# A decoder with five mixing layers: tanh gates, a group norm by power on GpSimd, copies and norms on two engines, and another order of quads

### Which function is being tuned?

```python
x = ln(x + causal_attention(x))                       # 16 heads of 8
x = ln(x + cross_attention(x, ctx, ctx, g, mask))     # softmax(q k / sqrt(8) + mask) * g, 16 heads
x = ln(x + base(x) + 2 * top2_of_8_lora_experts(x))
x = ln(x + W2(memory_filter(W1 x + b1)) + b2)         # causal filter of 40 taps
# retention: q, k rotated and scaled (xpos), decay mask per head, no softmax
ret = (q @ k.T * decay) @ v                           # q from x; k and v from ctx
ret = (ret - mean(ret)) / sqrt(var(ret) + 1e-5)       # group norm over the 8 features of a head
x = ln(x + (ret * silu(x @ g_w.T + g_b)) @ out_w.T + out_b)
# feed-forward net, 512 hidden
h = silu(w1(x) * s1) * (w2(x) * s2)
h = gelu(h1(h) * sh1)                                 # exact gelu
h = gelu(h2(h) * sh2)
x = ln(x + w3(h) * s3)
```

### Which lines change?

- Quads: `STEPS` puts the first retention pair ahead of the last pair of the cross attention, and A1 pairs earlier between A0 pairs. All lists of `ORDER` are new.
- Copies: of the 32 `copy` units of A0 nine go from VectorE to ScalarE.
- Norms: of the 24 `apply` operations (two 128x128 tensor_scalar each) nine go from GpSimd to VectorE: 1.1, 1.2, 2.3, 3.3, 4.0, 4.1, 5.1, 5.2 and 5.3 (sublayer.pair).
- Masks: the two conversions of the mask go from VectorE to the head of GpSimd's list.
- Gates: silu(u) becomes u/2 * (1 + tanh(u/2)). In the net ScalarE makes the tanh and VectorE does two multiplications instead of one; in retention ScalarE makes a biased copy and the tanh, and GpSimd adds and multiplies.
- Group norm of retention: the square goes from VectorE to GpSimd. The mean square is made with tokens on the partitions and the 16 heads in the columns (128x32 for a pair instead of 128x256); GpSimd raises it to the power -0.5 and spreads it over the head's 8 features; a transpose (`rgT`) brings it back, and VectorE multiplies. The square root on ScalarE and the reciprocal on VectorE fall away.
- The sum of `X` and the bias goes into `Z` instead of a buffer of its own; the keys of A1 have a buffer of their own, so that the load of `wh` waits for other operations.

```diff
-STEPS = [(A0, 0), (A0, 1), (A0, 2), (A1, 0), (A0, 3), (A1, 1), (A1, 2), (A1, 3), (RET, 0), (RET, 1), (RET, 2), (RET, 3)]
+STEPS = [(A0, 0), (A0, 1), (A1, 0), (A0, 2), (A1, 1), (A0, 3), (A1, 2), (RET, 0), (A1, 3), (RET, 1), (RET, 2), (RET, 3)]
...
 ORDER "ACT" (a part)
+        "exp.6.2 rT.4 copy.6.0 exp.6.3 rT.5 exp.7.0 exp.7.1 xT.0.1 exp.7.2 projQ1.1 copy.6.3 exp.7.3 xT.1.0 rT.6 "
...
 ORDER "DVE" (a part)
-        "decay.17.2 gate.3 grab.16 decay.17.3 decay.18.0 memY.2 grab.17 rstd.3.2 square.0 decay.18.1 experts.3 "
-        "decay.18.2 rstd.2.3 spread.0 decay.18.3 projQ4.2 decay.19.0 decay.19.1 projP.3 retY.0 decay.19.2 rstd.4.0 "
-        "dft.3 grab.18 decay.19.3 projV.2.1 decay.20.0 decay.20.1 decay.20.2 ff.0.0.0 memY.3 rstd.3.3 ff.0.0.1 "
+        "copy.17.1 copy.17.2 recip.17 dft.2 rg.0 outT.16 copy.17.3 retY.0 rstd.4.0 y.16 apply.4.0 outT.17 memY.2 y.17 "
+        "rstd.1.3 ff.0.0.0 ff.0.0.1 ff.0.0.2 ff.0.0.3 rstd.3.2 decay.18.0 decay.18.1 route.3 decay.18.2 gate.3 "
+        "decay.18.3 decay.19.0 decay.19.1 projQ4.2 experts.3 rstd.2.3 decay.19.2 apply.2.3 decay.19.3 projP.3 dft.3 "
...
 ORDER "POOL" (its head)
-        "xb.-1.0 xb.-1.1 vpad.0 bd.0.2 vpad.1 bd.0.3 recip.0 vpad.2 recip.1 recip.2 recip.3 bd.1.0 vpad.3 vpad.4 "
+        "masks xb.-1.0 vpad.0 recip.0 xb.-1.1 vpad.1 bd.0.2 recip.1 rstd.0.0 vpad.2 apply.0.0 bd.1.0 vpad.3 bd.1.1 "
...
 GpSimd
+                elif kind == "masks":
+                    pool.wait_ge(ld["maskI"], 16)
+                    pool.tensor_scalar(maskHi[:, :, :], maskI[:, :, :], -1.0, MASK_HI, ALU.add, ALU.mult)
+                    pool.tensor_scalar(maskLo[:, :, :], maskI[:, :, :], -1.0, MASK_LO, ALU.add, ALU.mult).then_inc(masks, 1)
                 elif kind == "square":
...
+                    pool.tensor_tensor(sq[:, :], cen[:, j % 2, :], cen[:, j % 2, :], ALU.mult).then_inc(cen_ready, 1)
+                elif kind == "cs":
+                    j, = arg
                     pool.wait_ge(silu_ready, j + 1)
+                    pool.tensor_scalar(tanhs[:, j % 2, :], tanhs[:, j % 2, :], 1.0, 1.0, ALU.add, ALU.mult).then_inc(gate1_ready, 1)
...
+                    pool.tensor_tensor(pair(silu, j), tanhs[:, j % 2, :], pair(silu, j), ALU.mult).then_inc(gate2_ready, 1)
...
                     pool.tensor_tensor(cs[:, j % 2, :], cen[:, j % 2, :], pair(silu, j), ALU.mult).then_inc(cs_ready, 1)
+                elif kind == "root":
...
+                    pool.tensor_tensor(rs[:, :, :].rearrange("p e h -> p (e h)"), vs[:, j % 2, :], mhalf[:, :].broadcast_to([128, 2 * H]),
+                                       ALU.pow).then_inc(rs_ready, 1)
...
+                    for e in range(2):
+                        last = pool.tensor_copy(rsx[:, e, :, :], inner(rs[:, e, :], DH))
+                    last.then_inc(rsx_ready, 1)
...
 ScalarE
+                act.copy(weightsT[:, unit_no(n, i) % RING, :, :], bank.rearrange("p (h q) -> p h q", h=HG)).then_inc(wT["ACT"], 1)
...
-                    act.activation(pair(silu, j), bank[:, 0:2 * S], ACT.Silu, bias=col("gb")).then_inc(silu_ready, 1)
...
-                    act.activation(sd[:, :], bank[:, 0:2 * S], ACT.Sqrt, bias=epsc[:, :]).then_inc(sd_ready, 1)
...
+                    act.activation(pair(silu, j), bank[:, 0:2 * S], ACT.Identity, bias=col("gb"))
+                    act.activation(tanhs[:, j % 2, :], bank[:, 0:2 * S], ACT.Tanh, bias=halves[:, 0:1], scale=0.5).then_inc(silu_ready, 1)
...
-                        act.activation(gateA[:, m % 2, :], bank[:, 0:2 * S], ACT.Silu, scale=col("s1", m)).then_inc(gateA_ready, 1)
+                        act.activation(gateA[:, m % 2, :], bank[:, 0:2 * S], ACT.Tanh, scale=halves[:, 1 + m:2 + m]).then_inc(gateA_ready, 1)
...
 VectorE
-                    link(dve.reciprocal(rsd[:, :], sd[:, :]))
...
-                    dve.tensor_tensor(rg[:, :], cs[:, j % 2, :], rsd[:, :], ALU.mult).then_inc(rg_ready, 1)
...
+                    dve.tensor_scalar(vs[:, j % 2, :], bank[:, 0:2 * H], EPS, 4.0, ALU.add, ALU.mult).then_inc(spread_ready, 1)
...
+                    dve.tensor_tensor(rg[:, :], bank[:, 0:2 * S], cs[:, j % 2, :], ALU.mult).then_inc(rg_ready, 1)
...
+                    for b in (2 * j, 2 * j + 1):
+                        last = dve.tensor_scalar(X[:, b, :], Z[:, b, :], nmean[:, m, b:b + 1], rstd[:, m, b:b + 1], ALU.add, ALU.mult)
+                    last.then_inc(x_ready["DVE"], 1)
...
-                    dve.scalar_tensor_tensor(hid[0][:, j % 2, m, :], bank[:, 2 * S:4 * S], col("s2", m),
-                                             gateA[:, m % 2, :], ALU.mult, ALU.mult).then_inc(hid_ready[0], 1)
+                    dve.scalar_tensor_tensor(gated1[:, :], gateA[:, m % 2, :], 1.0, bank[:, 0:2 * S],
+                                             ALU.add, ALU.mult).then_inc(gated1_ready, 1)
...
+                    dve.scalar_tensor_tensor(hid[0][:, j % 2, m, :], bank[:, 2 * S:4 * S], halves[:, 1 + KT + m:2 + KT + m],
+                                             gated1[:, :], ALU.mult, ALU.mult).then_inc(hid_ready[0], 1)
...
 TensorE
-                    pe.matmul(bank[:, 0:2 * S], mats[:, 0, :], sq[:, :], start=True, stop=True).then_inc(done, 1)
+                    for e in range(2):
+                        last = pe.matmul(bank[:, H * e:H * (e + 1)], sq[:, S * e:S * (e + 1)], mats[:, 0, 0:128:DH], start=True, stop=True)
+                    last.then_inc(done, 1)
+                elif kind == "rgT":
...
+                    for e in range(2):
+                        last = pe.transpose(bank[:, S * e:S * (e + 1)], rsx[:, e, :, :].rearrange("p h d -> p (h d)"), ident[:, :])
+                    last.then_inc(done, 1)
```

More of the change, by code:

```diff
@@ L61 @@
     "PE": (
[21 rows of a table removed]
[22 rows of a table added]
     ),
     "ACT": (
[13 rows of a table removed]
[14 rows of a table added]
     ),
     "DVE": (
[26 rows of a table removed]
[26 rows of a table added]
     ),
     "POOL": (
[10 rows of a table removed]
[10 rows of a table added]
     ),
     "SP": (
-        "apply.5.0 apply.5.1 apply.5.2 apply.5.3"
+        "wh apply.5.0 apply.5.1 apply.5.2 apply.5.3"
     ),
@@ L157 @@
 MISC_USES = dict(T=1, PV=1, rT=1, y=1, xT=1, projQ1=1, firstK=1, firstQ=1, projK=1, projV=1, projK4=2, projQ0=1, route=1, gatedT=1, experts=1, foldV=1,
-                 projP=1, memY=1, projQ4=2, silu=1, spread=1, retY=1, ffY=1, dft=1, idft=1, freqW=1, ff=1)
+                 projP=1, memY=1, projQ4=2, silu=1, spread=1, rgT=1, retY=1, ffY=1, dft=1, idft=1, freqW=1, ff=1)
 def build(nc, t):
@@ L179, in build @@
             turn |= {bank: bank for bank in range(SCORE_BANKS)}
-    ALL_UNITS = GROUPS * len(QUADS)
     with ExitStack() as ctx:
@@ L189, in build @@
         X = sb("X", [128, B, D])
-        XB = sb("XB", [128, B, D])
         Z = sb("Z", [128, B, D])
@@ L194, in build @@
         early = wh[:, :, :, :].rearrange("p a b c -> p (a b c)")
-        kT = early[:, 0:2 * B * S].rearrange("p (c n) -> p c n", c=2)
-        maskI = early[:, 2 * B * S:3 * B * S].bitcast(I32).rearrange("p (b s) -> p b s", b=B)
-        xT0 = early[:, 3 * B * S:4 * B * S]
-        ctxT = sb("ctxT", [128, B * S])
+        kT = [early[:, 0:B * S], sb("kT1", [128, B * S])[:, :]]
+        ctxT = sb("ctxT", [128, B * S])[:, :]
+        maskI = early[:, B * S:2 * B * S].bitcast(I32).rearrange("p (b s) -> p b s", b=B)
+        xT0 = early[:, 2 * B * S:3 * B * S]
         gT = sb("gT", [128, B, S])
@@ L253, in build @@
         sq = sb("sq", [128, 2 * S])
-        sd = sb("sd", [128, 2 * S])
-        rsd = sb("rsd", [128, 2 * S])
-        epsc = sb("epsc", [128, 1])
+        tanhs = sb("tanhs", [128, 2, 2 * S])
+        vs = sb("vs", [128, 2, 2 * H])
+        rs = sb("rs", [128, 2, H])
+        rsx = sb("rsx", [128, 2, H, DH])
         rg = sb("rg", [128, 2 * S])
@@ L262, in build @@
         gateA = sb("gateA", [128, 2, 2 * S])
+        gated1 = sb("gated1", [128, 2 * S])
         ysc = sb("ysc", [128, 2, D])
@@ L277, in build @@
         bkh = sb("bkh", [128, HG])
+        halves = sb("halves", [128, 1 + 2 * KT])
         ident = sb("ident", [128, 128])
@@ L295, in build @@
         probs_ready = sem("probs_ready")
-        wT = sem("weightsT_ready")
+        wT = {engine: sem(f"weightsT_ready_{engine}") for engine in ("DVE", "ACT")}
         vpad_ready = sem("vpad_ready")
@@ L317, in build @@
         rstd_ready = sem("rstd_ready")
-        x_ready = sem("x_ready")
+        x_ready = {engine: sem(f"x_ready_{engine}") for engine in ("POOL", "DVE")}
         xb_ready = sem("xb_ready")
@@ L333, in build @@
         cs_ready = sem("cs_ready")
+        gate1_ready = sem("gate1_ready")
+        gate2_ready = sem("gate2_ready")
         sq_ready = sem("sq_ready")
-        sd_ready = sem("sd_ready")
-        eps_ready = sem("eps_ready")
+        spread_ready = sem("spread_ready")
+        rs_ready = sem("rs_ready")
+        rsx_ready = sem("rsx_ready")
+        gated1_ready = sem("gated1_ready")
         rg_ready = sem("rg_ready")
```

(181 more changed lines are left out.)

### What does the profiler show before the change?

How to read it: one execution, slowest core, us unless ns; L and a number is a source line. 1 busy time by engine, 2 the same in 40 slices (tenths; PEclk the granted TensorE clock), 3 DMA queues, 4 the chain that set the end, 5 groups by cost and what they waited for, 6 DMA issues and landing times. The chain is left out here.

```text
span 268.4 us, 6267 instructions
## 1 busy us (share of the span) xinstructions
PE 246.8 (92%) x2069; PEld 179.7 (67%) x2069; DVE 194.1 (72%) x518; ACT 161.0 (60%) x654; POOL 86.3 (32%) x182
## 2 busy tenths in 40 slices
PE   8889999999999999999787768999999999999990
PEld 4445666757665776575474545767789788888990
DVE  2788999999999999999999999975684720020213
ACT  4799888889899767988711151354246724184120
POOL 0260024106145713353826564245303110000124
PEclk9999999999999999999999999999999999999998
DMA  6992000000000071000000000000000000000011
GB/s 157 374 302 96 2 1 4 0 2 2 4 2 0 4 266 50 0 4 0 2 1 2 0 2 1 1 2 0 2 2 1 0 2 0 0 0 2 1 39 39
DMA packets 4382, 9.22 MB, mean 34 GB/s; under 512 B 728, under 2 KB 2815, under 8 KB 4223
## 3 DMA queue, kind: packets, MB, share of 16 engines
q1 hardware_dynamic: 4350, 8.83, 9.6%
HBM read 8.30 MB, written 0.52 MB: 33 GB/s over the span
## 5 line engine op out<-in xcount | busy, mean ns | idle before, releaser
L583 ACT ACTIVATE probs<-ps,nmax 128x128 f32<-128x128 f32 x256 | 91.1, 399 | 10.9 <-DVE nmax L696 10.7
L583 ACT ACTIVATION_READ_ACCUMULATOR probs<-ps,nmax 128x1 f32 x256 | 60.3, 238 | 0.0
L1179 PE MATMUL ps<-hid,wh 128*128 128x256 f32 x256 | 57.0, 380 | 0.1
L543 POOL TENSOR_TENSOR rstd<-vpe,mhalf 128x2 f32<-128x2 f32 x24 | 16.8, 702 | 115.0 <-DVE vpe L817 115.0
L1179 PEld LDWEIGHTS ps<-hid,wh 128*128 128x128 f32 x256 | 48.1, 190 | 7.6 <-issue 1.2
L696 DVE TENSOR_REDUCE nmax<-ps 128x4 f32<-128x512 f32 x64 | 41.9, 679 | 3.7 <-PE ps L974 3.5
L983 PE MATMUL ps<-ident,probs 128*128 128x128 f32 x256 | 37.1, 277 | 0.4
L983 PEld LDWEIGHTS ps<-ident,probs 128*128 128x128 f32 x256 | 29.2, 141 | 10.6 <-issue 4.0
L674 ACT ACTIVATE hid<-ps,cols 128x256 f32<-128x256 f32 x32 | 13.2, 472 | 29.4 <-PE ps L1179 29.3
L974 PE MATMUL ps<-bd,statT 32*128 32x512 f32 x192 | 27.4, 639 | 1.2 <-DVE weightsT L718 0.7
L993 PE MATMUL ps<-weightsT,vpad 128*32 128x128 f32 x768 | 25.1, 275 | 0.6 <-DVE weightsT L711 0.5
(11 more groups left out here) (140 smaller groups left out, 397.8 us busy)
## 6 DMA issues: line engine op xcount, KB each, us to landing
wh<-in_wh SPq DMA_DIRECT2D x1, 2048.0 KB, 7.7
rows<-in_rows SPq DMA_DIRECT2D x1, 576.0 KB, 5.2
X<-in_X SPq DMA_DIRECT2D x1, 512.0 KB, 5.7
ctxT<-in_ctxT SPq DMA_DIRECT2D x1, 512.0 KB, 6.5
wh<-in_maskI SPq DMA_DIRECT2D x1, 512.0 KB, 7.4
gT<-in_gT SPq DMA_DIRECT2D x1, 512.0 KB, 8.0
wi<-in_wi SPq DMA_DIRECT2D x1, 512.0 KB, 6.6
out<-X SPq DMA_DIRECT2D x4, 128.0 KB, 1.7
```

Source lines behind the costliest of these rows:

```text
L543: pool.tensor_tensor(rstd[:, m, 2 * j:2 * j + 2], vpe[:, m, 2 * j:2 * j + 2], mhalf[:, :].broadcast_to([128, 2]), ALU.pow).then_inc(rstd_r ...
L583: last = act.activation(p, scores_ps(n, i)[:, S * h:S * (h + 1)], ACT.Exp, bias=nmax[:, u % (2 * GROUPS), h:h + 1], accum_out=rowsum[:, n ...
L1179: last = pe.matmul(bank[:, 2 * S * half:2 * S * (half + 1)], wh[:, layer - 1, c, o:o + 128], hid[layer - 1][:, j % 2, c, :], start=(c == 0 ...
```

### How long did it take before?

| | before |
|---|---|
| median of three runs | 271.39 us (269.69 to 273.47) |
| profiled execution, its own time | 270.19 us |
| its span | 268.4 us |
| TensorE (PE) busy | 246.8 us, 92% |
| VectorE (DVE) busy | 194.1 us, 72% |
| ScalarE (ACT) busy | 161.0 us, 60% |
| GpSimd (POOL) busy | 86.3 us, 32% |

### What was predicted before the run?

VectorE was taken to set the pace up to about 175 us, then TensorE. Of 15 us relieved or moved, about 7.5 plus some 2.5 us of TensorE idle time would return: 271.4 - 10 = 261 us, range 254 to 268.

### Faster or slower?

New time over old: 1.058, so slower.

The changed kernel is slower: 285.96 us median (284.6 to 286.78) against 270.54 us, a ratio of 1.058 (95% interval 1.050 to 1.066). The forecast was 261 us (254 to 268).

A forecast was written before the change was run, and what follows sets the result against it.

The forecast's parts named there:

- The sum: VectorE work ahead of the first hidden layer: net 8 us removed, some 7.5 us moved under matmuls; 10 us gained.
- the forecast's way to a slower kernel: GpSimd takes masks before staging values and keys, and more work per retention pair: 278 us; chance of slower 0.08.
- The reciprocal that the change took away: One wide reciprocal leaves VectorE ahead of the first hidden layer, counted as 1.7 us taken out.
- its 4 us at the start: GpSimd's masks, some 4 us ahead of staging values and keys, hold up the first quads: start loses 4 us.
- every gate: More GpSimd work per retention pair holds up every gate, so the end loses about 4 us too.
- the idle time of TensorE that comes back: About 7.5 of 10.4 us from 120 to 180 us, and some 2.5 us in the attention stage before.
- The six norms that came to VectorE: Six norms of 128x128 added to VectorE ahead of the first hidden layer, 0.3 us each, 1.7 us.
- The mechanism: VectorE sets the pace up to about 175 us; relieving it before the first hidden layer lets TensorE fill idle time.

### Why was the prediction wrong?

**The cause.** The kernel was forecast at 261 us, 10 us faster, and came out at 286 us. The group norm of retention now takes its root as a power on GpSimd, on a tile of 128 x 32. This one operation takes 5.42 us, four times, and TensorE, whose list puts the transpose of the root next, stands for 15.7 us in all and then runs for a while at its lower clock. With the power replaced by a product of the same shape at the same place the kernel took 265.0 us instead of 286.0; the span of its profiled execution fell by 19.6 us, 14.7 us of it idle time and 4.9 us of it busy time of TensorE. With the power for half the columns it took 275.5 us, half way between the two. With a square root on ScalarE and a reciprocal on VectorE in its place, all else kept, it took 269.2 us.

**The step that failed.** The sum added up what VectorE is rid of and priced the operations that come to GpSimd at nothing, without a reason; only the forecast's way to a slower kernel gave them some time. But the sum should have asked how long the new chain is from the variance to `rg` (the normalised and gated retention), and each of its links needed a price. That the power is dear could be read from the kernel before (groups of instructions): its layer norms take the same power on GpSimd, 0.70 us for 2 columns, nearly as much as a sum of 256 columns there.

```profile
L543 POOL TENSOR_TENSOR rstd<-vpe,mhalf 128x2 f32<-128x2 f32 x24 | 16.8, 702 | 115.0 <-DVE vpe L817 115.0
L560 POOL TENSOR_TENSOR XB<-X,rows 128x256 f32<-128x256 f32 x20 | 14.7, 747 | 9.9 <-DMA X<-in_X 9.9
```

One size does not tell a fixed price from a price by the column: from this row alone, 32 columns could be estimated at anything from 0.7 us (all fixed) to 11 us (all by the column, 16 x 0.70). It was in between, mostly by the column: 2, 16 and 32 columns took 0.705, 2.894 and 5.418 us, which is 0.157 us for each further column, while a product of 32 columns took 0.242 us. The reciprocal that the change took away was counted as a gain of 1.7 us on VectorE; what replaced it was counted as nothing.

**The way to a slower kernel that the forecast named** (278 us; its 4 us at the start and about as much at the end make 279) had the right engine and the wrong places. It let GpSimd's masks hold up the first quads. They took 1.05 us each, not 2 us, and the start did not lose 4 us: in the first 40 us TensorE was busy 37.4 us, against 36.5 us before, and the scores of the sixth quad begin at 43.8 us, against 42.9 us before. Its end, "every gate" held up by more work for GpSimd, is nearer to what happened, but it was priced at 4 us and it was the root that did it, not the gates: with the power replaced by a product GpSimd's three operations for the gates stayed, and TensorE did not wait for them.

**The rest of the sum** can be read from the kernel with the power replaced by a product, where everything but the root is as changed. Its span is 5.2 us below that of the kernel before; 10 us were forecast. Mis-sized was the idle time of TensorE that comes back. From 120 to 200 us it fell from 10.4 to 5.9 us, by 4.5 us where 7.5 were counted. Before 120 us it fell from 4.9 to 4.2 us, by 0.7 us where 2.5 were counted, since TensorE was nearly full there. The two make the 5.2 us. The six norms that came to VectorE took 0.37 us each, not 0.3.

The mechanism held only in part. The first hidden layer does start earlier, at 149.8 us instead of 170.6, so VectorE's work behind it runs beside the feed-forward net. But the idle time that came back is not TensorE's waiting for VectorE. By what released TensorE last, its waits from 120 to 200 us for VectorE were 3.1 us before and 3.2 us with the product, those for ScalarE 1.6 us both times, and those for GpSimd fell from 5.2 to 0.6 us. Most of them were for norms on GpSimd (`X`), some of which the change moves to VectorE; the forecast counted that move only as a load. The rows before, and then with the product (waits from 120 to 200 us):

```profile
PE ps L1072 <- POOL X L550: 4.0, 6, 1.1
PE ps L1061 <- POOL rexp L538: 1.2, 1, 1.2
...
PE ps L1143 <- DVE X L955: 0.8, 2, 0.6
PE ps L1132 <- POOL rexp L563: 0.6, 1, 0.6
```

This shows only the last link of each wait: GpSimd in turn had waited for VectorE's statistics. No run separates the moved norms from the new lists. What is left with the product are mostly waits of 0.5 to 0.7 us for one copy or one multiplication that the next matmul needs. Three of them (TensorE's timeline; the idle time and its releaser are in brackets):

```profile
167.65 0.68 PE L1177 MATMUL ps<-wf,xTs 128*128 128x128 f32 x4 [0.55 <-ACT xTs L693]
168.94 1.06 PE L1192 MATMUL ps<-ptime,fwd 128*85 128x256 f32 x4 [0.61 <-DVE ptime L907]
...
187.01 1.14 PE L1045 MATMUL ps<-bd,statT 32*128 32x512 f32 x8 [0.70 <-DVE weightsT L776]
```

In the first two the engine was itself waiting for TensorE and then took 0.37 and 0.42 us for its one operation, so less work for VectorE elsewhere would not have shortened them. In the third VectorE was busy: it made two multiplications by the decay mask, one after the other, before the next scores could start.

### What carries over to other kernels?

Price every operation that a change adds, on the engine that will run it, and do it along the chain to the next matmul, not by the engine's busy share: an engine at a third of its time can still hold up everything with one slow instruction. When an operation looks cheap because its tile is tiny, take its price at a second size before it is used on a wider one. Before counting on one engine's relief, look up which engine TensorE's waits are for. And a stand of TensorE can cost more than its length: here 14.7 us of idle time brought 4.9 us of slower matmuls.

### What did the runs show of the hardware?

- GpSimd's power of float32 took 0.705 us for 128x2, 2.894 us for 128x16 and 5.418 us for 128x32, 0.157 us a column; its product of 128x32 took 0.242 us. ScalarE's root of 128x32 took 0.229 us and VectorE's reciprocal 0.342 us.
- The granted clock fell behind some stands of TensorE and not behind others: to 0.55, 0.53 and 0.62 in the windows behind three of 4.1 to 4.4 us, while it was 1.00 behind one of 2.9 us; with the power for half the columns it was 0.67 in the 4.2 us from the end of a stand of 2.0 us, and 0.57 over 4.0 us behind waits of 1.22 and 0.55 us.
- It also differed between executions of one kernel: the mean granted clock was 0.958 to 0.976 over four executions with the whole power, 0.977 to 0.983 with half of it, and 0.996 to 0.998 with a product in its place.
